# Last feed-forward in two passes of 256 tokens; joint down projection; explicit gelu table load; key tile cleared by GpSimd

## What was changed

- `ct` is one step: the two weight matrices stand side by side in one tile `wd` of 128 columns, one matmul fills 128 rows, one ScalarE instruction adds both biases; ct_kv then lies on partitions 64 to 127, and so do the weights `wuk` and `wuv` that meet it.
- The second k3 tile is cleared by GpSimd behind its first norm step; VectorE clears the first one only.
- The gelu table is loaded by an explicit instruction at the beginning of the step of the first gate, ahead of that step's waits. For the last two passes there is one gelu load and no load of the exponential table behind.
- The feed-forwards are passes `(f, first token, last token)`. 23 are of 512 tokens; the last is split into tokens 0 to 255, which lies two units earlier, and 256 to 511. All its steps work on columns or tiles of the pass. Output of batches 2 and 3 goes through the tile `turned` in place of xn, with a semaphore of its own.
- A matmul of the constant tile `selr` writes PSUM bank 4 once (`blank`) before the masks are first copied there.
- Offsets in both tables of places are others, which reorders the streams in many spots. In the layers: VectorE runs `product` (and the `scale` behind it) before `prob_sums`; TensorE runs `product` before `down`, VectorE and TensorE `scale` before the three `up`; ScalarE `norms` and a `heads` square before `shifted`; SyncE the `swap` and `fetch` before weight loads that stood ahead of them. In the first block `mod` comes behind xT on TensorE, and ScalarE scales xn one exponential earlier.

```diff
 PLACES_A = {
-    "mod": dict(tensor=-13.2, vector=-12.1, scalar=-15.2),
+    "mod": dict(tensor=-11.55, vector=-11.05, scalar=-15.85),
-    "norm2": dict(tensor=10.7, vector=10.8, scalar=11.15, gpsimd=9.55),
+    "norm2": dict(tensor=10.7, vector=10.85, scalar=11.05, gpsimd=10.8),
...
+LAST = DEPTH * B - 1
+PASSES = [(f, 0, T) for f in range(LAST)] + [(LAST, 0, T // 2), (LAST, T // 2, T)]
...
-AFTER, UNIT = 33.9, 0.69
-EARLY = 10.8
+AFTER, UNIT = 33.6, 0.76
+EARLY = 9.2
 PLACES = {
-    "swap": dict(sync=0.75),
+    "swap": dict(sync=0.55),
-    "scale": dict(tensor=3.1, vector=3.4),
+    "scale": dict(tensor=3.0, vector=3.1),
-    "prob_sums": dict(vector=0.4, gpsimd=0.5),
+    "prob_sums": dict(vector=0.6, gpsimd=0.5),
-    "product": dict(tensor=3.35, vector=3.45),
-    "shifted": dict(scalar=3.55),
+    "product": dict(tensor=3.3, vector=3.45),
+    "shifted": dict(scalar=3.8),
...
-                engine.matmul(bk[0:AQ, :], (wdq, wdkv)[n][:, :], hT[:, :], start=True, stop=True).then_inc(fills, 1)
+                engine.matmul(bk, wd[:, :], hT[:, :], start=True, stop=True).then_inc(fills, 1)
...
-                for k_ in k3:
-                    engine.memset(k_[:, :, :, :].bitcast(F32), 0.0).then_inc(s_k3z, 1)
+                engine.memset(k3[0][:, :, :, :].bitcast(F32), 0.0).then_inc(s_k3z, 1)
...
             elif kind == "gate":
+                if c == 0 and q <= LAST:
+                    load_table(GELU)
...
-                if c == NC - 1:
-                    load_exp_ln()
+                if c == NC - 1 and q < LAST:
+                    load_table(EXP_LN)
...
                 if n == 0:
+                    engine.memset(k3[1][:, :, :, :].bitcast(F32), 0.0).then_inc(s_fill, 1)
```

More of the change, by code:

```diff
@@ L34 @@
 NEG = -1e30
-EXP_LN = 6
+EXP_LN, GELU = 6, 10
 GT = 4
@@ L187, in where, with columns, tiles, tiles_done @@
     return i, k // 2, k % 2, t
+LAST = DEPTH * B - 1
+PASSES = [(f, 0, T) for f in range(LAST)] + [(LAST, 0, T // 2), (LAST, T // 2, T)]
+def columns(q):
+    return slice(*PASSES[q][1:])
+def tiles(q):
+    _, lo, hi = PASSES[q]
+    return range(lo // P, hi // P)
+def tiles_done(q):
+    return sum(len(tiles(r)) for r in range(q + 1))
+def earlier(q):
+    return q - 1 if q <= LAST else LAST - 1
 FIRST = tuple((0, kind, half) for kind, half in ((0, 0), (1, 0), (0, 1), (1, 1), ("v", 0), ("v", 1), ("w1", 0),
                                                  ("w1", 1)))
-AFTER, UNIT = 33.9, 0.69
-EARLY = 10.8
+AFTER, UNIT = 33.6, 0.76
+EARLY = 9.2
 START, UP = 7.6, 0.0
 PLACES = {
-    "shift_parts": dict(gpsimd=-0.4),
+    "shift_parts": dict(gpsimd=-0.35),
     "heads": dict(tensor=-0.3, vector=0.45, scalar=-0.1),
-    "swap": dict(sync=0.75),
[L204 to L208, removed]
-    "scale": dict(tensor=3.1, vector=3.4),
+    "swap": dict(sync=0.55),
+    "rotate": dict(gpsimd=1.5),
+    "square_sums": dict(tensor=-0.05, scalar=0.1),
+    "norms": dict(tensor=0.45, vector=0.85, scalar=0.7),
+    "norm_parts": dict(gpsimd=0.65),
+    "norm_rows": dict(tensor=1.3, scalar=1.2),
+    "scale": dict(tensor=3.0, vector=3.1),
     "mask": dict(scalar=-0.95),
@@ L250, in order_b @@
             put(0.5 * m + 1.2, "clear", m)
+    if engine == "tensor":
+        put(START - 1.0, "blank")
     put(START - 2.0, "load_wo", 0, 0)
@@ L555, in tensor, with transpose_tiles @@
         pe = Once(engine)
-        def transpose_tiles(into, src):
-            for t in range(TT):
+        def transpose_tiles(into, src, which=range(TT)):
+            for t in which:
                 m = engine.transpose(into[:, t * P:(t + 1) * P], src(t), ident[:, :])
@@ L1003, in vector @@
-                for t in range(TT):
+                dve.wait_ge(s_statsb, tiles_done(q))
+                for t in tiles(q):
                     engine.bn_aggr(mv[:, t, :], stats[:, t, :]).then_inc(s_mvb, 1)
             elif kind == "up":
-                f, c = k
+                q, c = k
+                f, cols = PASSES[q][0], columns(q)
                 n = DI_CHUNKS[c][1]
-                dve.wait_ge(s_hlo, f + 1)
-                if f:
-                    dve.wait_ge(*bank_b.full("down", f - 1))
@@ L1215, in scalar @@
             elif kind == "feature_major":
-                f, = k
-                if f:
-                    act.wait_ge(*bank_b.full("down", f - 1))
+                q, = k
+                f, cols = PASSES[q][0], columns(q)
+                if q:
+                    act.wait_ge(*bank_b.full("down", earlier(q)))
                 act.wait_ge(*bank_b.full(*step))
-                engine.activation(hn, bk, ACT.Identity, bias=vec(("b", f // B)), scale=vec(("g", f // B))).then_inc(empties, 1)
-                if f:
-                    act.wait_ge(*bank_b.full("up", f - 1, NC - 1))
+                engine.activation(hn[:, cols], bk[:, cols], ACT.Identity, bias=vec(("b", f // B)), scale=vec(("g", f // B))).then_inc(empties, 1)
@@ L1223, in scalar @@
+                if q:
+                    act.wait_ge(*bank_b.full("up", earlier(q), NC - 1))
                 act.wait_ge(*bank_b.empty(*step))
-                engine.copy(hn_hi[:, :], hn).then_inc(s_hhi, 1)
+                engine.copy(hn_hi[:, cols], hn[:, cols]).then_inc(s_hhi, 1)
             elif kind == "gate":
-                f, c = k
+                q, c = k
+                f, cols = PASSES[q][0], columns(q)
                 n = DI_CHUNKS[c][1]
-                if f:
-                    act.wait_ge(*bank_b.full("down", f - 1))
```

284 lines of the change are left out of this document (157 added, 127 removed).

## The computation

```python
# first block (adaLN-modulated x goes in as h)
ct_q  = h @ Wd_q + b;  ct_kv = h @ Wd_kv + b            # 128 -> 64 each
query = ct_q @ Wu_q + rope(ct_q @ Wq_r)
key   = ct_kv @ Wu_k + rope(h @ Wk_r);  value = ct_kv @ Wu_v
x = x + gate * (softmax(query key^T / 12) value @ Wo + b)
# then, for each of 6 layers
x = local_attention(shift_tokens(x)) @ Wo + x
xn = layernorm(shift_tokens(x)) * g + b
a, gate = split(xn @ W1 + b1)                            # 2 x 341
x = (a * gelu(gate)) @ W2 + b2 + x
```

## The kernel as it stood

| | us |
|---|---|
| median of 3 runs | 1947.02 (1946.04 to 1949.22) |
| the profiled execution: its own time | 1946.15 |
| its span | 1944.2 |
| PE, DVE, ACT, POOL busy | 1797.3, 1645.9, 1189.2, 1280.8 |

### Profiler output for the unedited kernel

One profiled execution on the slowest core, in us unless ns is written; L12 is line 12 of the kernel. 1 busy time (PEld: TensorE's weight loads), 2 busy tenths in 40 slices (PEclk: granted clock), 3 DMA queues, 4 the chain that ended last, 5 costly groups with the idle time before them and its releaser, 6 DMA issues.

```text
span 1944.2 us, 49754 instructions
## 1 busy us (share of the span) xinstructions
PE 1797.3 (92%) x19294; PEld 1229.8 (63%) x19294; DVE 1645.9 (85%) x2749; ACT 1189.2 (61%) x2142; POOL 1280.8 (66%) x1673
## 2 busy tenths in 40 slices
PE   6999998789999999999999999999999999999986
PEld 3444454366666667676666666666666767676764
DVE  6877785899889888998898889888988899889982
ACT  2566565456666566656665666566766666667664
POOL 3112112777788777877787777768877788787761
PEclk7999999899999999999999999999999999999998
DMA  2000010355455554555545555545555455555541
GB/s 75 1 1 6 6 40 18 129 182 180 156 175 169 178 173 161 175 183 171 171 162 180 167 175 168 180 154 171 174 178 168 161 172 188 173 171 174 185 157 61
DMA packets 190726, 275.65 MB, mean 142 GB/s; under 512 B 23262, under 2 KB 87324, under 8 KB 190236
## 3 DMA queue, kind: packets, MB, share of 16 engines
q1 hardware_dynamic: 188988, 270.48, 42.2%
q10 hardware_dynamic: 1504, 2.00, 0.3%
HBM read 72.11 MB, written 52.43 MB: 64 GB/s over the span
## 4 chain that ended last, share of the span: by engine, by line
DVE 31%; PE 28%; POOL 9%; issue 8%; ACT 6%; POOLq 0%; DVEq 0%; ACTq 0%
DVE turned L941 10%; DVE kz L961 10%; PE psum L563 5%; PE psum L565 4%; PE psum L564 4%; DVE rd L977 3%; PE psum L755 3%; PE psum L794 3%; PE psum L734 3%; PE psum L766 3%; DVE smax L968 3%; POOL u L1349 2%; DVE pt L985 2%; PE psum L700 2%; ACT L1232 2%
## 5 line engine op out<-in xcount | busy, mean ns | idle before, releaser
L941 DVE SCALAR_TENSOR_TENSOR turned<-psum,vecs,tabs 128x1024 f32<-128x1024 f32 x384 | 487.6, 1270 | 13.8 <-POOL u L1349 7.8
L1142 ACT ACTIVATE sq<-psum 128x512 f32<-128x512 f32 x384 | 226.7, 590 | 108.7 <-PE psum L565 108.7
L1349 POOL TENSOR_TENSOR qT<-turned,swapped 128x512 f32<-128x512 f32 x192 | 242.6, 1285 | 71.9 <-PE psum L734 69.7
L1349 POOL TENSOR_TENSOR u<-turned,swapped 128x512 f32<-128x512 f32 x192 | 242.3, 1284 | 41.6 <-DMA swapped<-turned 41.3
L1338 POOL TENSOR_TENSOR sdiff<-sdiff,rqs 128x512 f32<-128x512 f32 x192 | 201.2, 1048 | 98.3 <-DVE sdiff L973 97.0
L961 DVE TENSOR_TENSOR kz<-u,psum 64x512 f32<-64x512 f32 x384 | 259.3, 675 | 5.6 <-PE psum L722 2.9
L755 PEld LDWEIGHTS psum<-pxT,v 128*64 128x64 f32 x6144 | 194.7, 138 | 70.3 <-issue 65.9
L1321 POOL TENSOR_TENSOR px<-px,rd 128x512 f32<-128x512 f32 x192 | 202.0, 1052 | 36.4 <-DVE rd L979 34.7
L755 PE MATMUL psum<-pxT,v 128*64 128x64 f32 x6144 | 221.2, 225 | 2.5 <-DMA pxT<-scratch 1.6
L734 PE MATMUL psum<-kz,qT 128*32 128x128 f32 x6144 | 211.7, 276 | 5.4 <-DVE kz L961 4.5
L563 PE MATMUL psum<-xs_hi,wqk_hi 128*128 128x512 f32 x384 | 179.6, 468 | 38.1 <-DVE turned L941 33.8
(11 more groups left out here) (187 smaller groups left out, 3603.9 us busy)
## 6 DMA issues: line engine op xcount, KB each, us to landing
swapped<-turned SPq DMA_DIRECT2D x384, 256.0 KB, 2.8
scratch<-pt SPq DMA_DIRECT2D x192, 256.0 KB, 2.1
pxT<-scratch SPq DMA_DIRECT2D x384, 128.0 KB, 3.0
v<-v SPq DMA_DIRECT2D x192, 192.0 KB, 2.5
w_raw<-in_wqkv SPq DMA_DIRECT2D x36, 256.0 KB, 3.3
v<-v SPq DMA_DIRECT2D x144, 64.0 KB, 2.1
wo<-in_wo SPq DMA_DIRECT2D x12, 256.0 KB, 3.4
w_raw<-in_w SPq DMA_DIRECT2D x12, 170.5 KB, 2.9
```

The costliest lines, as they stand in the source:

```text
L941: engine.scalar_tensor_tensor(out=turned[:, n % NROT, :, :], in0=both, scalar=vec(("ks" if which else "qs", i)), in1=tabs[:, 2 * which:2 * ...
L1142: engine.activation(sq[:, n % NSQ, :], bank(n % 2), ACT.Square).then_inc(s_sq, 1)
L1349: engine.tensor_tensor(u[:, n % GT, :] if which else qT[:, m_, :], turned[:, n % NROT, 0, :], swapped[:, n % NSWAP, :], ALU.add).then_inc( ...
```

## On the chip

New time over old: 0.9864, so faster.

The changed kernel takes 1918.45 us (median of four runs, 1917.88 to 1922.44), the kernel before 1946.53 on the same chip (1945.38 to 1949.22). The ratio is 0.9864, 95% interval 0.9849 to 0.9878. That is 28.1 us of gain by the medians (26.5 by the ratio) where 37 were forecast. The profiled execution is the slowest of the four, 1922.44 with a span of 1920.6, so the two traces show 23.6 of it. Three markers in the traces cut the span into parts: the first rope on DVE, the first output product of the layers on DVE (first line named `rT<-psum,rT 128x128`), and the last one.

A forecast was written before the change was run, and what follows sets the result against it. The prediction took PE to bound 17 of each 62.75 us behind a feed-forward and DVE the rest. Its terms, 8.2 + 4.0 + 0.5 - 0.5 + 16 + 0.6 + 8.3 = 37.1 us, gave 1910, range 1886 to 1934.

The forecast's parts named there:

- case B: Rival: DVE was the bound all along in the layers, half of its 109.5 us of waits comes back, 1871; chance 0.16.
- case A: Rival: only the ends move, the new order in the layers merely renames the waits, 1926; chance 0.26.
- The start, -8.2: Start: with the second clearing memset moved from DVE to GpSimd, the first rope starts at about 18.7, 8.2 us sooner.
- Cover is there: Start: GpSimd has time for the 7.2 us clearing, since its next step waits for a weight DMA until past 15.
- The first block, -4.5: First block: -2.6 us for one matmul fewer in batches 1 to 3, -1.4 for earlier ScalarE scaling, -0.5 for the seam.
- The gelu table: Feed-forwards: the early load wins 0.6 us over 23 of them, staying on the chain, and 1.28 in the last.
- The order in the layers, -16: Layers: four reorderings of steps together win 16 us, bounds 0 and -55.
- (b): Layers: `product` and `scale` before `prob_sums` on DVE only renames waits and wins 42 x 0.15 = 6 us.
- case C: Rival: later `prob_sums` makes `apply` late behind feed-forwards; slower, 2006 in full or 1966 at half; chance 0.05.
- (a): Layers: `scale` before the three `up` takes one matmul, 0.23 us, from PE's stretch; 21 x 0.23 = 5 us won.
- (d): Layers: on SyncE the `swap` goes before a load of wo, 1.0 us for each of 5 layers, 5 us won.
- The last feed-forward, -8.3: End: two half-width passes win 8.8 us, zeroing copy 0.2 and gelu load 1.3, less 2.0 for a GpSimd collision.

The follow-up runs named there:

- l_down_third: The changed kernel without two of the three matmul groups of `down` in every feed-forward pass; 1878.67 us, ratio 0.9658.
- d_loads_three: The changed kernel with three table loads (gelu, exponential, gelu) ahead of each first gelu in place of one; 2013.39 us, ratio 1.0344.
- v_norms_early: The changed kernel with DVE's small `norms` copy of the two even groups moved ahead of `product`, `scale` and `prob_sums`; 1904.44 us, ratio 0.9795.
- u_gelu_auto: The changed kernel without its explicit gelu table loads; 1917.86 us, ratio 0.9850.
- d_gelu_twice: The changed kernel with each explicit gelu load issued twice, the second dropped by the build; 1916.04 us, ratio 0.9847.
- u_one_pass: The changed kernel with the last feed-forward in one pass of 512 tokens; 1921.04 us, ratio 0.9878.
- u_tables_layers: The changed kernel with the order of the layers as it was before the change; 1924.50 us, ratio 0.9895.

## Looking back

### Why the prediction was nearly right, and where it was off

*What bounds the kernel.* Behind a feed-forward it is PE, as said: l_down_third gave back 34 of PE's 41 us in the layers where DVE as the bound allowed 24, and so put case B out. That DVE bounds the rest, as the prediction also said, no run tested by itself. The time, 1918, lies halfway between the forecast (1910) and case A (1926); the layers, with 5.4 to 7.2 us of the 16, lie nearer to A.

*The start, -8.2, was -3.6.* The step that failed is "Cover is there". It asked whether GpSimd had time for the clearing, and not what the clearing does to DVE beside it. The first copy out of PSUM ran in 0.18 during the clearing; the next one, from SBUF to SBUF, stood until it ended. With that mended the first rope came at 18.88. The Trainium skill ("SBUF — State Buffer", Who interferes with whom) says that a tensor_scalar on DVE may use a second pair of ports which it shares with GpSimd, that the pair is held for a whole instruction, and that the later of the two stands still. The rows agree: 5.25 us instead of 0.17, ended with GpSimd's 6.92. With that rule and the prediction's own times, DVE's small operation ready at about 9.5 and the clearing over at 14.7, `mod` comes some 5 us later and the term is about -3, an estimate; -3.6 was measured.

*The first block, -4.5, was -7.9 in the traces.* (Kernels that are alike up to the layers differ by as much there, as the last section shows.) The order was costed at 1.9 (1.4 for ACT's earlier scaling, 0.5 for the seam) and is worth 4 to 6, but not by the way given: the wait for the scaled xn stayed (6.3 us before, 6.2 after). The joined matmul, at 2.6, isn't contradicted and isn't confirmed.

*The gelu table.* As forecast in both halves: it stays on the chain 23 times (d_loads_three), and leaves it in the last feed-forward (2.1 us for the 1.3 counted). No drain between load and gelu, here either: 1124.62 + 1.28 = 1125.90, gelu at 1125.92.

*The order in the layers, -16, was -6 to -7.* The failed step is (b): "So the waits change their name and 0.1 to 0.2 is won: 42 x 0.15 = -6. Ends: 0 and -40.5". It is +7 to +10, outside its ends. Two things were wrong with it. It put the later reductions at nothing, though they feed GpSimd's px and stand ahead of `rq`, on which ScalarE and then PE wait. And it took DVE's work to be the same in either order, in the one unit of the earlier trace rows; by the traces DVE is busy for 13.6 us more in the layers, while its idle time fell by 19, more than the 16 that were forecast. The first is case C's place at about a tenth of its full price: `apply` was hardly made late (PE waits 1.5 us for pxT, 0.2 with the reductions first), `rq` was. How the cost divides between the two is open.

The other edits of the order won 14.6 us (1511.7 to 1497.1), against the 10 of (a) and (d). Term (a) and (d) weren't undone one by one. For (d), GpSimd waits less for the swapped halves, 37.4 us before and 14.1 after.

The spacing of the feed-forwards came out near the forecast, and this was luck. From first to last load it went from 62.74 to 62.11 (forecast 62.0), but of these 0.63 a gap 0.39 are the last of the 23 gaps alone (31.7 to 22.8), which belongs to the end: the first pass lies two units earlier. Nor is 62.75 the length of a batch, as the prediction reads it. From the first `down` (492.3) to the first w_raw (1788.7) a batch takes 64.82 us on average, in place of 65.05 (503.7 to 1804.7): it fell by 0.23 and not by the forecast's 0.75. That this is the 0.23 of term (a) is chance, since (b) and (d) are in it too.

*The last feed-forward, -8.3, was -6.7.* Mechanism as written, the collision on GpSimd included. What was missed is PE's clock: the first pass's matmuls run at its lower level (0.21 us apart, against 0.12 for the second pass); PE had been idle for 4.5 of the 5.6 us before them.

*The sum.* The four errors are +4.6, -3.4, +10.7 and +1.6, 13.5 in all by the traces. The median run is 4 us below the profiled one, and the time came out 8.5 above the forecast.

### What to carry to other kernels

When work is moved to another engine, ask what it does to the engine it is moved away from: beside a long GpSimd clearing a DVE instruction from SBUF to SBUF may stand still. When two steps of an engine change places, follow both results to their readers, and add up the engine's own work again: here DVE waited 16 us less and the layers gained 5 to 7. And look for the small instruction behind which a whole engine starts late: in the chain of a wait of 0.84 us on PE, 0.19 us of DVE stood 2.5 us too far back, and that was the cheapest gain here.

### What the hardware showed that I had not expected

The same instructions take different times ahead of the layers, from one execution to the next, and the granted clock differs with them. The stretch 200 to 320 us in the traces of the change and of v_norms_early, which have the same instructions there:

```profile
200.00:320.00 120.00, 113.53 (x614) 60.57 (x613) 84.01 (x152) 76.38 (x94) 24.34 (x40) 0.97 0.08 26
```
```profile
200.00:320.00 120.00, 112.36 (x618) 59.88 (x616) 84.30 (x153) 77.79 (x97) 24.39 (x40) 1.00 0.08 26
```

With 0.97 the first product comes at 393.0, with 1.00 at 383.9; in d_loads_three and l_down_third, also at 1.00, at 385. It isn't this stretch alone: u_gelu_auto has 1.00 here and 390.2. This is as large as most terms of the prediction. The kernel before stays within 9 us over its runs (1942.9 to 1951.8), single changed kernels scatter by as much as 18 (u_gelu_auto, 1909.3 to 1927.2). The time that TensorE spent at its lower level goes with it. Before the first product it is 34.1 us in v_norms_early (383.9), 58.0 in the change (393.0) and 68.3 in d_gelu_twice (395.2). Between the two products it is 6.8 us in u_one_pass (1503.3), 13.7 in the change (1506.3) and 17.1 in u_gelu_auto (1508.4), but 3.4 in the kernel before and 0.0 in u_tables_layers, both with the old order of the layers. What brings the clock down in these places was not tried; for this reason the stretch between the two products stands beside every time above.
